# A Swin attention and depthwise convolution kernel: a strip's transposes and attention one slot after its scores, its projection one slot after that

**Trace summary.** How to read it: one execution, slowest core, us unless ns; L and a number is a source line. 1 busy time by engine, 2 the same in 40 slices (tenths; PEclk the granted TensorE clock), 3 DMA queues, 4 the chain that set the end, 5 groups by cost and what they waited for, 6 DMA issues and landing times. The chain is left out here.

```text
span 1127.7 us, 36996 instructions; the slowest of 8 cores (1107.1 to 1127.7 us)
## 1 busy us (share of the span) xinstructions
PE 927.1 (82%) x15696; PEld 719.5 (64%) x15696; DVE 904.0 (80%) x1784; ACT 733.3 (65%) x1404; POOL 793.3 (70%) x725
## 2 busy tenths in 40 slices
PE   2699998888879887889878988788878899789563
PEld 1577876666666665666666667666656667667332
DVE  3366778879986898778888799878988788888898
ACT  1466666767586665767767675776767677677442
POOL 0444545978587786877768786887868787697664
PEclk9999999999998898989999899998999999899767
DMA  7300020000130003000030000300000000000002
GB/s 195 111 3 2 3 87 3 25 17 23 33 100 10 24 25 102 22 25 11 24 108 25 16 24 11 108 25 25 25 17 22 16 19 25 22 25 24 25 20 87
DMA packets 13700, 42.73 MB, mean 38 GB/s; under 512 B 2400, under 2 KB 7008, under 8 KB 12640
## 3 DMA queue, kind: packets, MB, share of 16 engines
q1 hardware_dynamic: 11936, 39.00, 10.4%
q10 hardware_dynamic: 1600, 1.37, 0.5%
HBM read 20.64 MB, written 19.73 MB: 36 GB/s over the span
## 5 line engine op out<-in xcount | busy, mean ns | idle before, releaser
L880 POOL TENSOR_TENSOR yt<-yt,prod 128x448 f32<-128x448 f32 (+1 forms) x240 | 316.0, 1317 | 24.7 <-ACT prod L745 5.2
L1165 DVE SCALAR_TENSOR_TENSOR ym<-x1m,weff,ym 128x784 f32<-128x784 f32 (+1 forms) x248 | 305.8, 1234 | 14.7 <-ACT ym L721 11.7
L858 POOL TENSOR_TENSOR P<-P,rc 128x392 f32<-128x392 f32 x192 | 208.3, 1089 | 70.8 <-DVE rc L1001 62.9
L851 POOL TENSOR_TENSOR sT<-sT,mx 128x392 f32<-128x392 f32 x192 | 167.0, 874 | 106.9 <-DVE mx L987 106.9
L453 PE MATMUL psT<-ident,P 128*128 128x128 f32 x768 | 132.5, 298 | 90.2 <-POOL P L858 88.9
L699 ACT ACTIVATE PT<-psT 128x392 f32<-128x392 f32 x192 | 95.5, 497 | 170.9 <-PE psT L453 168.6
L390 PE MATMUL psR<-xn,wm 128*128 128x400 f32 x384 | 188.4, 575 | 8.2 <-DVE bpc L951 8.0
L453 PEld LDWEIGHTS psT<-ident,P 128*128 128x128 f32 x768 | 86.6, 147 | 117.2 <-POOL P L858 111.4
L745 ACT ACTIVATE prod<-x1t,weff 128x448 f32<-128x448 f32 (+1 forms) x240 | 135.1, 629 | 28.0 <-POOL yt L880 28.0
L390 PE MATMUL psO<-om,wm 128*128 128x392 f32 x256 | 113.1, 525 | 37.1 <-DVE ots L1008 37.1
L390 PE MATMUL psR<-xts,wth 128*128 128x400 f32 x192 | 138.4, 721 | 0.0
(11 more groups left out here) (109 smaller groups left out, 1802.2 us busy)
## 6 DMA issues: line engine op xcount, KB each, us to landing
Xm<-in_x SPq DMA_DIRECT2D x7, 1568.0 KB, 7.9
out<-ym SPq DMA_DIRECT2D x24, 392.0 KB, 2.4
Xt<-in_x SPq DMA_DIRECT2D x16, 392.0 KB, 10.1
out<-yt SPq DMA_DIRECT2D x23, 224.0 KB, 2.1
out<-ym SPq DMA_DIRECT2D x7, 420.0 KB, 2.7
Xm<-in_x SPq DMA_DIRECT2D x2, 784.0 KB, 12.1
out<-yt SPq DMA_DIRECT2D x7, 140.0 KB, 2.5
out<-Xm SPq DMA_DIRECT2D x2, 224.0 KB, 2.7
```

The costliest lines, as they stand in the source:

```text
L851: TT(v, v, per_window(mx[:, u, :]), ALU.subtract).then_inc(centred, 1)
L858: TT(v, v, per_window(rc[:, u, :]), ALU.mult).then_inc(probs, 1)
L880: TT(acc, acc, product(q, i), ALU.add).then_inc(conv_p, 1)
L1165: v_.scalar_tensor_tensor(out=y, in0=v, scalar=weff[:, n % 2, 0, tap:tap + 1], in1=y, op0=ALU.mult, op1=ALU.add).then_inc(conv_m, 1)
```

**Timings so far.**

- time, median of 3 runs: 1133.49 us (1125.22 to 1154.68)
- the profiled execution: 1129.68 us
- span of its slowest core: 1127.7 us (cores 1107.1 to 1127.7)
- TensorE matmul busy: 927.1 us (82%)
- VectorE busy: 904.0 us (80%)
- ScalarE busy: 733.3 us (65%)
- GpSimd busy: 793.3 us (70%)
- mean granted TensorE clock of that core: 0.934
- DMA: 42.73 MB, mean 38 GB/s

**Computes.**

```python
# x: (64, 56, 56, 192) f32
# layer 0: group norm, shifted-window attention (7 x 7 windows, 6 heads of 32), residual
x = x + L0(_gn(x))
    xs  = roll(x, (-3, -3));  xw = windows of 49 tokens
    qkv = xw @ qkv_w + qkv_b
    attn = softmax(q @ k^T * 32 ** -0.5 + bias + mask)
    out = (attn @ v) @ proj_w + proj_b;  roll back
# layer 1: group norm, depthwise 3 x 3 convolution over 192 channels, residual
x = x + depthwise_conv(_gn(x), w) + b
# _gn: 32 groups of 6 channels, mean and variance over (56, 56, 6), eps 1e-5
```

**Patch.** The attention of a strip is spread over one more slot. Scores and softmax stay at lag 1; all three transposes of probabilities and all three attention products now run at lag 2, and projection, residual and the statistics of the result at lag 3. The convolution's lags grow by one, to 12 and 13. The values tile V gets a third buffer. The order inside the slot changes on all four engines: on TensorE the projection follows the scores, and transposes and attention alternate with the q, k and values products; on ScalarE the input's normalisation opens the slot, and the second pair of the tail's products moves from its start to after the split; on GpSimd the second pair of additions moves ahead of the normalisation of u = 1, and the low part of the input comes last; on VectorE the low part of the attended values (`o_lows`) moves to the end of the slot.

```diff
@@ -32,7 +32,7 @@
 EPS = 1e-5
 
 
-LAG_STATS, LAG_NORM, LAG_SCORES, LAG_OUT, LAG_CONV, LAG_TAIL = -10, -1, 1, 2, 11, 12
+LAG_STATS, LAG_NORM, LAG_SCORES, LAG_OUT, LAG_PROJ, LAG_CONV, LAG_TAIL = -10, -1, 1, 2, 3, 12, 13
 UNITS = HEADS // 2
 PAIRS = WIN // 2
 
@@ -84,7 +84,7 @@
         km = sb("km", [128, 2, TOK])
         qt = sb("qt", [TAIL, 2, TOK])
         kt = sb("kt", [TAIL, 2, TOK])
-        V = sb("V", [128, 2, PAIRS, CH])
+        V = sb("V", [128, 3, PAIRS, CH])
 
         sT = sb("sT", [128, UNITS, TOK])
         mx = sb("mx", [128, UNITS, WIN])
@@ -467,7 +467,7 @@
                         hd = u + 3 * top
                         o0, c0 = 32 * (hd % 4), (hd // 4) * (TOK // 2) + pair * L
                         for w in range(2):
-                            last = mm(psO[o0:o0 + 32, w, c0:c0 + L], V[64 * w:64 * w + L, r % 2, pair, 32 * hd:32 * hd + 32],
+                            last = mm(psO[o0:o0 + 32, w, c0:c0 + L], V[64 * w:64 * w + L, g % 3, pair, 32 * hd:32 * hd + 32],
                                       PT[64 * w:64 * w + L, u, (2 * pair + top) * L:(2 * pair + top + 1) * L],
                                       start=True, stop=True)
                 last.then_inc(av_done, 1)
@@ -529,9 +529,9 @@
                 last.then_inc(gn_pe[k], 1)
 
             def slot(n, r):
-                s, o, b = stage(n, r, LAG_SCORES), stage(n, r, LAG_OUT), (n, r)
+                s, o, e, b = stage(n, r, LAG_SCORES), stage(n, r, LAG_OUT), stage(n, r, LAG_PROJ), (n, r)
                 a1, a2 = stage(n, r, LAG_STATS + 1), stage(n, r, LAG_STATS + 2)
-                o1, o2 = stage(n, r, LAG_OUT + 1), stage(n, r, LAG_OUT + 2)
+                e1, e2 = stage(n, r, LAG_PROJ + 1), stage(n, r, LAG_PROJ + 2)
                 if (n, r) == (-1, STRIPS - 1):
                     fold()
                 if (n, r) == (0, 0):
@@ -539,49 +539,48 @@
                     pe.wait_ge(w_low, 1)
                     pe.wait_ge(pool_ready, 1)
                     pe.wait_ge(bias_ready, 2)
-                if (n, r) == (0, LAG_SCORES):
+                if (n, r) == (0, LAG_OUT):
 
                     pe.wait_ge(p_clear, 1)
                 if closes(*a2):
 
                     pe.wait_ge(gn[0], upto(GN_DVE[0], a2[0], 8, IMAGES - 1))
-                if closes(*o2):
-
-                    pe.wait_ge(gn[1], upto(GN_DVE[1], o2[0], 9, IMAGES - 1))
+                if closes(*e2):
+
+                    pe.wait_ge(gn[1], upto(GN_DVE[1], e2[0], 9, IMAGES - 1))
                 if live(*s):
                     scores(*s)
-                if live(*o):
-                    transpose_probs(*o, 2)
+                if live(*e):
+                    project(*e, 0)
+                    project(*e, 1)
                 if live(*b):
                     qk(*b, 0)
                 if live(*o):
-                    attend(*o, 2)
+                    transpose_probs(*o, 0)
                 if live(*b):
                     qk(*b, 1)
-                if closes(*o1):
-                    averages(1, o1[0], 0, s)
+                if live(*o):
+                    attend(*o, 0)
+                    transpose_probs(*o, 1)
+                if closes(*e1):
+                    averages(1, e1[0], 0, s)
                 if closes(*a1):
                     averages(0, a1[0], 0, s)
                 if live(*b):
                     qk(*b, 2)
                 if live(*o):
-                    project(*o, 0)
-                    project(*o, 1)
-                if live(*s):
-                    transpose_probs(*s, 0)
+                    attend(*o, 1)
+                    transpose_probs(*o, 2)
                 if live(*b):
                     values(*b, 0)
-                if closes(*o1):
-                    averages(1, o1[0], 1, s)
+                if live(*o):
+                    attend(*o, 2)
+                if closes(*e1):
+                    averages(1, e1[0], 1, s)
                 if closes(*a1):
                     averages(0, a1[0], 1, s)
-                if live(*s):
-                    attend(*s, 0)
-                    transpose_probs(*s, 1)
                 if live(*b):
                     values(*b, 1)
-                if live(*s):
-                    attend(*s, 1)
 
             schedule(slot)
 
@@ -677,8 +676,8 @@
                 act.wait_ge(v_done, upto(2, g, i + 1))
                 if i == 0:
 
-                    act.wait_ge(av_done, upto(3, g - 2, 3))
-                A(V[:, r % 2, 2 * i:2 * i + 2, :].rearrange("p a c -> p (a c)"), psR[:, place(n, r, 3 + i), 0:2 * CH],
+                    act.wait_ge(av_done, upto(3, g - 3, 3))
+                A(V[:, g % 3, 2 * i:2 * i + 2, :].rearrange("p a c -> p (a c)"), psR[:, place(n, r, 3 + i), 0:2 * CH],
                   ACT.Copy).then_inc(v_out, 1)
 
             def exponentials(n, r, u):
@@ -755,44 +754,44 @@
                 if c == (IMAGES - 1, 0):
                     main_diagonals()
                 cm, cn = stage(n, r, LAG_CONV), stage(n, r, LAG_CONV - 1)
+                if live(*m):
+                    normalise(*m, 0)
+                    normalise(*m, 1)
                 if streamed(*c, TAIL_DRAIN):
                     products(*c, c[1] % 2 * 2 + 0)
-                    products(*c, c[1] % 2 * 2 + 1)
-                if live(*o):
-                    evacuate_pt(*o, 2)
+                if live(*s):
+                    exponentials(*s, 0)
                 if live(*b):
                     evacuate_qk(*b, 0)
                 if live(*s):
-                    exponentials(*s, 0)
+                    exponentials(*s, 1)
+                if live(*o):
+                    evacuate_pt(*o, 0)
+                if live(*b):
+                    evacuate_qk(*b, 1)
+                if live(*s):
+                    exponentials(*s, 2)
+                if live(*o):
+                    evacuate_pt(*o, 1)
+                if streamed(*cm, MAIN_DRAIN) and cm[1] == 0:
+                    first_tap(*cm)
+                if live(*b):
+                    evacuate_qk(*b, 2)
+                if live(*o):
+                    evacuate_pt(*o, 2)
+                if live(*m):
+                    split(*m)
+                if streamed(*c, TAIL_DRAIN):
+                    products(*c, c[1] % 2 * 2 + 1)
+                if live(*b):
+                    evacuate_v(*b, 0)
                 if live(*o):
                     evacuate_o(*o, 0)
                     evacuate_o(*o, 1)
                 if live(*b):
-                    evacuate_qk(*b, 1)
-                if live(*s):
-                    exponentials(*s, 1)
-                if live(*b):
-                    evacuate_qk(*b, 2)
-                if streamed(*cm, MAIN_DRAIN) and cm[1] == 0:
-                    first_tap(*cm)
-                if live(*s):
-                    exponentials(*s, 2)
-                if live(*m):
-                    normalise(*m, 0)
+                    evacuate_v(*b, 1)
                 if streamed(*cn, MAIN_DRAIN) and cn[1] in (2, 4, 6):
                     first_tap(*cn)
-                if live(*s):
-                    evacuate_pt(*s, 0)
-                if live(*m):
-                    normalise(*m, 1)
-                if live(*b):
-                    evacuate_v(*b, 0)
-                if live(*s):
-                    evacuate_pt(*s, 1)
-                if live(*m):
-                    split(*m)
-                if live(*b):
-                    evacuate_v(*b, 1)
 
             def main_diagonals():
 
@@ -893,7 +892,7 @@
 
             def slot(n, r):
                 s, m, c = stage(n, r, LAG_SCORES), stage(n, r, LAG_NORM), stage(n, r, LAG_TAIL)
-                a1, o1 = stage(n, r, LAG_STATS + 1), stage(n, r, LAG_OUT + 1)
+                a1, e1 = stage(n, r, LAG_STATS + 1), stage(n, r, LAG_PROJ + 1)
                 if live(*s):
                     centre(*s, 0)
                     centre(*s, 1)
@@ -902,22 +901,20 @@
                 if live(*s):
                     centre(*s, 2)
                     normalise(*s, 0)
+                if streamed(*c, TAIL_DRAIN):
+                    add_products(*c, c[1] % 2 * 2 + 1)
                 if live(*s):
                     normalise(*s, 1)
-                if closes(*o1):
-                    power(1, o1[0])
+                if closes(*e1):
+                    power(1, e1[0])
                 if closes(*a1):
                     power(0, a1[0])
-                if streamed(*c, TAIL_DRAIN):
-                    add_products(*c, c[1] % 2 * 2 + 1)
+                if live(*s):
+                    normalise(*s, 2)
                 if live(*m):
                     if live(*s):
-                        pool.wait_ge(probs, upto(3, gidx(*s), 2))
-                    if streamed(*c, TAIL_DRAIN):
-                        pool.wait_ge(conv_p, 8 * step(*c) + 4 * (c[1] % 2) + 4)
+                        pool.wait_ge(probs, upto(3, gidx(*s), 3))
                     low_tail(*m)
-                if live(*s):
-                    normalise(*s, 2)
 
```

(51 more changed lines are left out.)

**Estimate beforehand.** A GpSimd-ScalarE hand-over ring was taken to bound each slot: 15.3 plus about 0.6 gives 15.9 us, 0.55 less, times 64 strips 35 us, less 5 to 6 us at the end: net about 29 us, 1105 us (1066 to 1142, 8 in 10).

**After the run.** The edit cost 3.4% of the run time.

The changed kernel took 1168.01 us (median of 4 runs, 1167.32 to 1168.71), the kernel before beside it 1132.47 us: a ratio of 1.0336, 95% interval 1.0286 to 1.0386. It is slower. Of the kernel before's four runs one (1154.68 us) fell in a slower state and is left out of the ratio; the other three average 1130.05 us, so the loss is 38 us. The span of its slowest core grew from 1127.7 to 1166.9 us, by 39.2 us; the mean granted clock of that core hardly moved (0.934 before, 0.928 after).

What follows compares the result with a forecast made beforehand.

Steps and rivals of the forecast that it cites:

- The ring: Hand-overs inside a slot between GpSimd's centrings, additions, normalisations and low part and seven ScalarE instructions; put at 15.3 us.
- the ScalarE stretch: Seven ScalarE instructions before GpSimd's second additions: last exponential, two transpose evacuations, two of q and k, split, products; about 3.9 us.
- the period before: Time of one slot in the kernel before, taken as (1025.7 - 401.8) / 38 = 16.4 us.
- The waits that the change was to take away: TensorE's 88.9 us for probabilities, VectorE's 61.0 for attended values, GpSimd's 62.2 for group variance; should mostly go.
- the term for hand-overs and norms: About 0.6 us a slot, added to the 15.3 us for hand-overs and each image's two normalisations.
- The extra slot: The pipeline is one slot longer; at the end it costs about its four additions, 5 to 6 us.
- The strongest other way: ScalarE reaches the products later, behind transposes waiting on slowed TensorE: half a microsecond more a slot, 1170 us; slower by over 2%: 0.17.

**Why the prediction was wrong.**

The forecast was 1105 us: a slot of 15.9 us in place of 16.4, times 64, which gives 35 us, less 6 us for one slot more at the end. The 15.9 us were a ring of hand-overs between GpSimd and ScalarE, 15.3 us, and 0.6 us for hand-overs and for the group norms. The kernel took 1168 us. Slots are measured below from one low part of the input on GpSimd, which comes once in each, to the next, as means over five images from the middle; an ordinary slot is one without group norm work, and an image has eight slots and two group norms.

**The main cause.** Two things, both in the order of work. First, the ordinary slot gained nothing: it takes 15.4 us after and took 15.2 us before, because the order closes a ring between GpSimd and ScalarE of that length: GpSimd's second additions wait for products that ScalarE makes only after GpSimd's centrings, the last exponential and the split. With a convolution tap taken from VectorE in every slot the ordinary slots stayed within 0.01, 0.01 and 0.23 us of what they were, so VectorE does not set them; that the ring does is read from the chain of waits, and with that tap away opening the ring took them from 15.3 to 14.7 us. Second, and the larger part of the loss, VectorE's low part of the attended values, which the next slot's projection needs, stands last in VectorE's slot, behind the finishing of a group norm, the padding and a tap: TensorE waits 6.78 us for it there, then projects at a granted clock of 0.50 in 4.27 us instead of 2.28, and that slot takes 22.8 us. With that low part put ahead of the norm's finishing alone, the slot fell to 19.9 us and the kernel to 1142.6 us, a ratio to before of 1.014 instead of 1.034. With ScalarE's products put early as well, and its normalisation of the input later, it took 1114.3 us, a ratio of 0.987: the extra pipeline stage itself does not cost the time, and with another order it gains 1.3%.

**The ring was sized right.** It was put at 15.3 us from the durations of its members (as rounded they add up to 15.4); the ordinary slots are 15.1, 15.5 and 15.6 us, and GpSimd waits 166.7 us for the products, at the place named. Its members were not all right: the ScalarE stretch, put at 3.9 us for seven instructions of its own, takes 3.8 us in the trace and runs in part over TensorE's attention and transpose.

**The comparison with the period before failed.** The 16.4 us were a mean over all slots of an image, of which three hold group norm work: 17.7, 18.2 and 19.0 us. The ordinary ones had 15.2 us already. A ring of 15.3 us was set against a mean that the norms had raised; against the ordinary slot it offered nothing. The waits that the change was to take away did go (TensorE's 88.9 us for the probabilities altogether, VectorE's from 61.0 to 22.5 us), and the ordinary slot got no shorter for it. What set it in the kernel before was not tested.

**The step that failed: the term for hand-overs and norms was mis-sized.** It was put at 0.6 us a slot. An image takes 136.6 us, which is 13.4 us over eight ordinary slots of 15.4 us: 1.7 us a slot. Before, the same reckoning gives 131.0 - 8 x 15.2 = 9.4 us, or 1.2 us a slot; with that number the sum would have been 16.5 us, and no gain. At the pace of these images the term is (1.7 - 0.6) x 64 = 70 us out. The strips as measured missed their forecast by 64 us (29.0 us more from the first strip's scores to the last's, where 35 us less were forecast), so this is nearly the whole miss. The slots behind the norms are also where opening the ring told most: with ScalarE's second products put back early, and nothing else, the fifth slot of an image fell from 22.8 to 20.2 us, the eighth from 18.1 to 15.6 us, and the kernel took 1147.1 us. The prediction looked at waits that would go and not at what the diff put in front of `o_lows`: the norm's finishing and the padding were already in the order that it showed.

**The extra slot** was put at 5 to 6 us; from the last scores to the end the kernel takes 7.5 us more. The start gave another 2.7 us. GpSimd's wait for the variance fell from 62.2 to 31.2 us, as foreseen, but its power (the reciprocal deviation, which the norm's finish needs) then stood behind the ring: at the second norm it started 2.1 us after the variance, against 0.1 us before.

**The strongest other way** named 1170 us, close to the time, by another road: ScalarE late in every slot, behind transposes that wait on a slowed TensorE. That it came close is chance. The slow clock is there, but in three of an image's eight slots (the fifth, sixth and eighth, at a mean granted clock of 0.79, 0.89 and 0.91), and its projections at 0.50 and 0.56 stand behind VectorE's low part; the ordinary slots held 1.00 and grew by 0.2 us.

**What was mistaken in the experiments, too.** Opening the ring alone, by putting ScalarE's second products back at the start of its slot, was expected to take the ordinary slot to 14.0 to 14.8 us. It took it to 15.1: VectorE, 81% busy over that kernel's span, is busy for 97% of such a slot. With the ring open and a tap of about 1.1 us taken from VectorE the mean ordinary slot is 14.7 us, so VectorE is the next limit only in part. What holds the rest, ScalarE's chain in every other slot by the trace, was not tested by itself.

**What to carry to other kernels.**

Compare like with like: before a ring of hand-overs is set against a measured period, separate the ordinary periods from those with extra work, since a mean over both hides that the ordinary one is already at its limit. When an instruction that another engine waits for is moved to the end of an in-order queue, list everything that can stand in front of it, also what comes only once in eight slots. When one wait is opened, look at the busy share of the next engine inside that slot, not over the span.

**What the runs showed of the hardware.**

VectorE's convolution taps and GpSimd's additions do not run beside each other freely: the one that starts second takes longer. In the changed kernel a tap that starts just after one of GpSimd's additions takes 1.94 us; another of the same size, which starts just ahead of an addition, takes 1.08 us (timeline, start us, us, engine, line):

```profile
569.48 1.94 DVE L1162 SCALAR_TENSOR_TENSOR ym<-x1m,weff,ym 128x840 f32<-128x840 f32 x1
...
577.29 1.08 DVE L1162 SCALAR_TENSOR_TENSOR ym<-x1m,weff,ym 128x840 f32<-128x840 f32 x1
```

```profile
568.11 2.42 POOL L879 TENSOR_TENSOR yt<-yt,prod 128x448 f32<-128x448 f32 x2
...
576.00 3.37 POOL L879 TENSOR_TENSOR yt<-yt,prod 128x448 f32<-128x448 f32 x2 [3.07 <-ACT prod L744]
```

The pair of additions takes 2.42 us in the first place and 3.37 us in the second. Over all eight cores of that kernel the 376 taps of 128x784 that start with more than 0.6 us of an addition still to go take 1.79 us in the median (1.43 to 1.97), and the 528 during which GpSimd runs nothing 1.03 us (0.98 to 1.04). The additions of 128x448 take 1.68 us in the median where they start with more than 0.6 us of a tap to go (484), 1.14 us without a tap (522) and 1.13 us where the tap starts in the addition (362). The Trainium skill, "Advanced Engine Details and Errata", section "GPSIMD Details", says that GpSimd shares a read and a write interface with VectorE and conflicts with its instructions that have two SBUF inputs, as the tap has; the trace agrees. It may be part of why opening the ring did not simply free VectorE: in an image's second slot its 24 instructions were busy for 13.5 us in the changed kernel and for 14.2 us with ScalarE's products put early, where GpSimd worked beside it for more of the slot (13.0 us instead of 11.7). In the third slot GpSimd's time grew as well (12.1 to 13.3 us) and VectorE's did not (14.6 and 14.5 us), so that reading is not shown.
